# Window attention with two heads in the partition halves, units of 128 partitions, and the projection in the slot of its attention

## The edit

Scores now lie in three units per strip. Unit u holds heads u and u + 3, one in each partition half, for all 8 windows, so every pass of the softmax is over 128 partitions x 392 elements, and there are three of each where there were two over 588 (four of 294 for the bias). V stays as it comes from the product, two windows in the partition halves, and is moved in two passes over 128 partitions instead of eight over 64. The attention matmul contracts the 49 tokens of one window and writes 32 channels of one head. The transposed probabilities of a strip have three buffers instead of two. The projection of a strip, its residual and its statistics come in the slot of its last attention unit, one slot earlier than before, and the order on all engines is new. The convolution's weights and bias have two buffers, so the second norm of an image no longer waits for the convolution of the image before to end.

```diff
-LAG_STATS, LAG_NORM, LAG_SCORES, LAG_OUT, LAG_PROJ, LAG_CONV, LAG_TAIL = -10, -1, 1, 2, 3, 11, 12
+LAG_STATS, LAG_NORM, LAG_SCORES, LAG_OUT, LAG_CONV, LAG_TAIL = -10, -1, 1, 2, 11, 12
+UNITS = HEADS // 2
+PAIRS = WIN // 2
...
-        V = sb("V", [128, 2, WIN, 3, 64])
+        V = sb("V", [128, 2, PAIRS, CH])
...
-        PT = sb("PT", [128, 2, 3 * 2 * L])
+        PT = sb("PT", [128, UNITS, TOK])
...
+                p0, c0 = 64 * (hd // 3), w * L
+                return mm(psS[p0:p0 + L, hd % 3, c0:c0 + L], q[p:p + 32, r % 2, c0:c0 + L],
                           k[p:p + 32, r % 2, c0:c0 + L], start=True, stop=True)
...
+            def attend(n, r, u):
...
+                for pair in range(PAIRS):
+                    for top in range(2):
+                        hd = u + 3 * top
+                        o0, c0 = 32 * (hd % 4), (hd // 4) * (TOK // 2) + pair * L
+                        for w in range(2):
+                            last = mm(psO[o0:o0 + 32, w, c0:c0 + L], V[64 * w:64 * w + L, r % 2, pair, 32 * hd:32 * hd + 32],
+                                      PT[64 * w:64 * w + L, u, (2 * pair + top) * L:(2 * pair + top + 1) * L],
+                                      start=True, stop=True)
...
-                for w in range(2):
-                    for odd in range(2):
-                        src = psR[64 * w:64 * w + 64, place(n, r, 3 + i), 0:2 * CH].rearrange(
-                            "p (a q e d) -> p a q e d", a=2, q=3, e=2)[:, :, :, odd, :]
-                        dst = V[64 * odd:64 * odd + 64, r % 2, 4 * i + w:4 * i + w + 3:2, :,
-                                32 * odd:32 * odd + 32]
-                        A(dst, src, ACT.Copy).then_inc(v_out, 1)
...
+                A(V[:, r % 2, 2 * i:2 * i + 2, :].rearrange("p a c -> p (a c)"), psR[:, place(n, r, 3 + i), 0:2 * CH],
+                  ACT.Copy).then_inc(v_out, 1)
...
+                v_.tensor_tensor(sT[:, u, :], psS[:, u, 0:TOK], BM[:, int(r == STRIPS - 1), u, :],
+                                 ALU.add).then_inc(biased, 1)
...
+                v_.reduce_max(mx[:, u, :], sT[:, u, :].rearrange("p (w j) -> p w j", j=L), AX.X).then_inc(maxed, 1)
```

More of the change, by code:

```diff
@@ L45 @@
 MAIN_DRAIN, TAIL_DRAIN = 3, 2
-CONSTS = 8
+CONSTS = 11
 MAIN_STEP, TAIL_STEP = 2 * WS, 8
@@ L254, in x1tail, with attended, by_pair @@
             return grid(x1t, p0, p1, (n % 2) * (TAIL_ROWS * XW), TAIL_ROWS, r0, nr, c0, ncol)
+        def attended(tl):
+            p1, c0 = (128, 0) if tl == 0 else (64, TOK // 2)
+            return psO[0:p1, :, c0:c0 + TOK // 2].rearrange("p w (a i) -> p a w i", i=L)
+        def by_pair(v):
+            return v.rearrange("p (a w i) -> p a w i", w=2, i=L)
         def stage(t_img, r, lag):
@@ L401, in _, with score @@
             pe.wait_ge(psum_clear, 1)
-            def score(r, pair, w, hd):
+            def score(r, w, hd):
                 q, k = (qt, kt) if hd in (3, 4) else (qm, km)
-                p, c0, col = 32 * (3 if hd == 5 else hd % 3), (pair * 2 + w) * L, (hd // 3 * 4 + pair) * L
-                return mm(psS[64 * w:64 * w + L, hd % 3, col:col + L], q[p:p + 32, r % 2, c0:c0 + L],
+                p = 32 * (3 if hd == 5 else hd % 3)
+                p0, c0 = 64 * (hd // 3), w * L
+                return mm(psS[p0:p0 + L, hd % 3, c0:c0 + L], q[p:p + 32, r % 2, c0:c0 + L],
@@ L408, in score, with scores @@
                           k[p:p + 32, r % 2, c0:c0 + L], start=True, stop=True)
-            def scores(n, r, h):
+            def scores(n, r):
                 g = gidx(n, r)
-                if h == 0:
-                    pe.wait_ge(biased, upto(4, g - 1, 4))
-                else:
[L417 to L443, removed]
+                pe.wait_ge(qk_out, upto(4, g, 4))
+                pe.wait_ge(biased, upto(3, g - 1, 3))
@@ new lines, in scores @@
+                for w in range(WIN):
+                    done = score(r, w, 2)
+                    if w == WIN - 1:
+                        done.then_inc(group_scored, 1)
+                    score(r, w, 0)
+                    score(r, w, 1)
+                for w in (0, 1):
+                    score(r, w, 3)
+                    score(r, w, 4)
+                pe.wait_ge(group_scored, g + 1)
+                for w in range(2, WIN):
+                    done = score(r, w, 3)
+                    if w == WIN - 1:
+                        done.then_inc(s_done, 1)
+                    done = score(r, w, 4)
+                    if w == WIN - 1:
+                        done.then_inc(s_done, 1)
+                    score(r, w - 2, 5)
@@ new lines, in scores, with transpose_probs @@
+                score(r, WIN - 2, 5)
+                score(r, WIN - 1, 5).then_inc(s_done, 1)
+            def transpose_probs(n, r, u):
+                g = gidx(n, r)
+                pe.wait_ge(probs, upto(3, g, u + 1))
+                if u:
+                    pe.wait_ge(pt_out, upto(3, g, u))
+                else:
+                    pe.wait_ge(pt_out, upto(3, g - 1, 3))
+                for pair in range(PAIRS):
+                    c0 = (u * WIN + 2 * pair) * 64
+                    last = nc.tensor.transpose(psT[:, 0, pair * 128:pair * 128 + 128],
@@ L444, in transpose_probs @@
                                                P[:, r % 2, c0:c0 + 128], ident[:, :])
                 last.then_inc(pt_done, 1)
[L447 removed]
+            def attend(n, r, u):
                 g = gidx(n, r)
[L449 to L452 removed]
+                pe.wait_ge(pt_out, upto(3, g, u + 1))
+                if u == 0:
+                    pe.wait_ge(v_out, upto(2, g, 2))
                     pe.wait_ge(resid, upto(4, g - 1, 4))
[L455 to L461 removed]
+                for pair in range(PAIRS):
+                    for top in range(2):
[5 more added lines that the diff above has]
+                                      start=True, stop=True)
@@ L574, in slot @@
                 if live(*b):
+                    values(*b, 0)
+                if closes(*o1):
+                    averages(1, o1[0], 1, s)
+                if closes(*a1):
+                    averages(0, a1[0], 1, s)
+                if live(*s):
+                    attend(*s, 0)
+                    transpose_probs(*s, 1)
+                if live(*b):
                     values(*b, 1)
+                if live(*s):
+                    attend(*s, 1)
             schedule(slot)
@@ L700, in evacuate_o, with evacuate_pt @@
+            def evacuate_pt(n, r, u):
+                g = gidx(n, r)
+                act.wait_ge(pt_done, upto(3, g, u + 1))
+                if u == 0:
+                    act.wait_ge(av_done, upto(3, g - 1, 3))
+                src = psT[:, 0, :].rearrange("p (s i) -> p s i", i=64)[:, :, 0:L]
+                A(PT[:, u, :].rearrange("p (s i) -> p s i", i=L), src, ACT.Copy).then_inc(pt_out, 1)
             def evacuate_o(n, r, tl):
@@ L788, in slot @@
                 if live(*m):
+                    normalise(*m, 1)
+                if live(*b):
+                    evacuate_v(*b, 0)
+                if live(*m):
                     split(*m, 0)
                 if live(*s):
-                    exponentials(*s, 1)
+                    evacuate_pt(*s, 1)
                 if live(*m):
@@ L830, in tables @@
                 for row in range(2):
-                    for col in range(2):
-                        last = TT(BM[:, row, col, :].rearrange("p (h j) -> p h j", j=L), b0[:, :, :],
-                                  mk[:, row, col, :].unsqueeze(1).to_broadcast([128, HEADS, L]), ALU.add)
+                    for u in range(UNITS):
+                        TT(BM[:, row, u, 0:TOK - L].rearrange("p (w j) -> p w j", j=L),
+                           b0[:, u, :].unsqueeze(1).to_broadcast([128, WIN - 1, L]),
+                           mk[:, row, 0, :].unsqueeze(1).to_broadcast([128, WIN - 1, L]), ALU.add)
+                    last = TT(BM[:, row, :, TOK - L:TOK], b0[:, :, :],
+                              mk[:, row, 1, :].unsqueeze(1).to_broadcast([128, UNITS, L]), ALU.add)
                 last.then_inc(bias_table, 1)
@@ L908, in slot @@
                 if live(*s):
+                    centre(*s, 2)
                     normalise(*s, 0)
+                if live(*m):
+                    low(*m)
+                if live(*s):
+                    normalise(*s, 1)
+                if closes(*o1):
+                    power(1, o1[0])
+                if closes(*a1):
+                    power(0, a1[0])
                 if streamed(*c, TAIL_DRAIN):
                     add_products(*c, c[1] % 2 * 2 + 1)
-                if live(*s):
-                    centre(*s, 1)
-                if closes(*a1):
-                    power(0, a1[0])
                 if live(*m):
-                    low(*m)
+                    if live(*s):
+                        pool.wait_ge(probs, upto(3, gidx(*s), 2))
+                    if streamed(*c, TAIL_DRAIN):
+                        pool.wait_ge(conv_p, 8 * step(*c) + 4 * (c[1] % 2) + 4)
```

(106 more changed lines are left out.)

196 lines of the change are left out of this document (85 added, 111 removed).

## What the kernel has to compute

```python
# x: (64, 56, 56, 192); windows of 7x7 shifted by 3, six heads of 32 channels
def _L0_conv_ref(x, ...):
    xw = windows(roll(x, -3))                       # B, 64 windows, 49 tokens, 192
    qkv = (xw @ qkv_w + qkv_b)
    attn = einsum('bwihd,bwjhd->bwhij', q * HD**-0.5, k) + bias + mask
    attn = softmax(attn)
    out = einsum('bwhij,bwjhd->bwihd', attn, v)
    return roll(unwindow(out @ proj_w + proj_b), 3)
def _L1_conv_ref(x, w, b):                          # depthwise 3x3
    return conv(x, w, groups=192) + b
x = x + _L0_conv_ref(_gn(x), ...)                   # _gn: group norm, 32 groups
x = x + _L1_conv_ref(_gn(x), ...)
```

## Where the time went without the edit

| | before |
|---|---|
| time, median of 3 | 1116.45 us (1115.58 to 1127.83) |
| span of the profiled execution, slowest core | 1116.8 us |
| busy, whole span: PE, DVE, ACT, POOL | 954.2, 972.5, 863.0, 848.5 us |
| busy in 100 to 200 us: PE, DVE, ACT, POOL | 97.29, 77.00, 78.66, 51.13 us of 100 |
| busy in 400 to 600 us: PE, DVE, ACT, POOL | 179.29, 190.52, 165.30, 165.65 us of 200 |
| chain that ended last | PE 29%, DVE 28%, POOL 24%, issue 9%, ACT 7% |
| L460 PE, attention matmuls | 3072, 167.6 us busy, 234 ns each |
| L1002 DVE, sums | 128, 97.6 us, 762 ns each |
| L1011 DVE, reciprocals, 500 to 840 us | 42, 9.5 us, 227 ns each |

### Its profile

How to read it: one execution, slowest core, us unless ns; L and a number is a source line. 1 busy time by engine, 2 the same in 40 slices (tenths; PEclk the granted TensorE clock), 3 DMA queues, 4 the chain that set the end, 5 groups by cost and what they waited for, 6 DMA issues and landing times.

```text
span 1116.8 us, 31907 instructions; the slowest of 8 cores (1107.0 to 1116.8 us)
## 1 busy us (share of the span) xinstructions
PE 954.2 (85%) x13200; PEld 828.4 (74%) x13200; DVE 972.5 (87%) x1721; ACT 863.0 (77%) x1853; POOL 848.5 (76%) x659
## 2 busy tenths in 40 slices
PE   1699999988988888989889888888889889888663
PEld 1588888877877777877788777777778778777542
DVE  3256778899999999999999998999999989988898
ACT  1577788789878887888878897788878888788542
POOL 1445554898879996898869887798869988698755
PEclk9999999899989999899979999899999999899667
DMA  7400002000030003000030002100000000000001
GB/s 203 109 2 2 2 7 83 16 24 25 10 109 24 25 25 103 21 25 10 25 109 25 17 25 73 46 25 24 25 18 21 24 25 11 22 24 25 23 36 74
DMA packets 13249, 42.49 MB, mean 38 GB/s; under 512 B 1840, under 2 KB 6576, under 8 KB 12208
## 3 DMA queue, kind: packets, MB, share of 16 engines
q1 hardware_dynamic: 11936, 39.00, 10.5%
q10 hardware_dynamic: 1168, 1.45, 0.5%
HBM read 20.71 MB, written 19.73 MB: 36 GB/s over the span
## 4 chain that ended last, share of the span: by engine, by line
PE 29%; DVE 28%; POOL 24%; issue 9%; ACT 7%; DMA 2%; ACTq 0%; POOLq 0%; SPq 0%; DVEq 0%
PE psR L387 13%; POOL yt L886 12%; DVE ym L1178 10%; POOL sT L850 6%; PE psO L460 4%; PE psO L387 4%; PE psT L443 4%; PE psS L407 3%; DVE mx L993 3%; DVE sT L987 3%; POOL xml L865 2%; DVE sm L1002 2%; POOL xts L873 2%; ACT V L678 1%; POOL P L858 1%
## 5 line engine op out<-in xcount | busy, mean ns | idle before, releaser
L886 POOL TENSOR_TENSOR yt<-yt,prod 128x448 f32<-128x448 f32 (+1 forms) x240 | 337.9, 1408 | 25.1 <-ACT prod L744 6.3
L1178 DVE SCALAR_TENSOR_TENSOR ym<-x1m,weff,ym 128x784 f32<-128x784 f32 (+1 forms) x248 | 348.9, 1408 | 3.8
L858 POOL TENSOR_TENSOR P<-P,rc 128x588 f32<-128x588 f32 x128 | 169.6, 1325 | 84.2 <-DVE rc L1011 81.2
L850 POOL TENSOR_TENSOR sT<-sT,mx 128x588 f32<-128x588 f32 x128 | 178.3, 1393 | 72.0 <-DVE mx L993 71.7
L460 PE MATMUL psO<-PT,V 128*64 128x49 f32 x3072 | 167.6, 234 | 31.7 <-ACT PT L697 28.8
L460 PEld LDWEIGHTS psO<-PT,V 128*64 128x64 f32 x3072 | 139.7, 139 | 69.9 <-ACT PT L697 32.2
L678 ACT ACTIVATE V<-psR 64x192 f32<-64x192 f32 x512 | 165.5, 323 | 16.2 <-PE psR L387 5.2
L443 PE MATMUL psT<-ident,P 128*128 128x128 f32 x768 | 142.3, 296 | 5.9 <-ACT PT L697 3.2
L744 ACT ACTIVATE prod<-x1t,weff 128x448 f32<-128x448 f32 (+1 forms) x240 | 135.6, 631 | 13.4 <-POOL yt L886 12.8
L686 ACT ACTIVATE P<-sT 128x588 f32<-128x588 f32 x128 | 90.6, 707 | 63.6 <-POOL sT L850 62.6
L387 PE MATMUL psR<-xmh,wmh 128*128 128x400 f32 x192 | 88.8, 463 | 59.1 <-POOL xts L873 50.8
(11 more groups left out here) (127 smaller groups left out, 2490.0 us busy)
## 6 DMA issues: line engine op xcount, KB each, us to landing
Xm<-in_x SPq DMA_DIRECT2D x7, 1568.0 KB, 8.0
out<-ym SPq DMA_DIRECT2D x24, 392.0 KB, 2.4
Xt<-in_x SPq DMA_DIRECT2D x16, 392.0 KB, 9.9
out<-yt SPq DMA_DIRECT2D x23, 224.0 KB, 2.0
out<-ym SPq DMA_DIRECT2D x7, 420.0 KB, 2.6
Xm<-in_x SPq DMA_DIRECT2D x2, 784.0 KB, 12.3
out<-yt SPq DMA_DIRECT2D x7, 140.0 KB, 1.8
out<-Xm SPq DMA_DIRECT2D x2, 224.0 KB, 2.7
```

Of the source, the lines that this page charges most:

```text
L850: TT(v, v, per_head(mx[:, h, :]), ALU.subtract).then_inc(centred, 1)
L858: TT(v, v, per_head(rc[:, h, :]), ALU.mult).then_inc(probs, 1)
L886: TT(acc, acc, product(q, i), ALU.add).then_inc(conv_p, 1)
L1178: v_.scalar_tensor_tensor(out=y, in0=v, scalar=weff[:, 0, tap:tap + 1], in1=y, op0=ALU.mult, op1=ALU.add).then_inc(conv_m, 1)
```

## Measured

New time over old: 1.247, so slower.

The changed kernel takes 1393.99 us (median of 4 runs, 1392.25 to 1399.86); the kernel before took 1122.14 us in the runs beside it. The ratio is 1.247, 95% interval 1.2405 to 1.2534: a quarter slower, where 1100 us had been forecast. Some executions of these kernels are slower by some per cent, with the cores of a die at a lower granted clock; the ratios, and the times given for the experiments, leave them out, so that 1393.99 over 1122.14 is not quite 1.247.

The account below looks back on a forecast made before the run. It took VectorE as the bound after the first image (busy 190.5 of 200 us) and summed 1116 + 22 - 38 - 8 - 8 = 1084 us, plus about 16 for the new chain: 1100 us, 1065 to 1138 in 8 of 10 cases.

Parts of the forecast that it names:

- its extra passes: VectorE softmax: three passes replace two, plus a third reciprocal; about 0.35 us more a strip, 22 us over 64 strips.
- its idle time: VectorE's idle time, 0.77 us a strip: if most of it goes, 0.6 us a strip, 38 us come back.
- the new chain from attention to residual within one slot: Allowance added for this chain: about 16 us, half of what the idle time gave back.
- mostly waits: TensorE after the first image: mostly waits, so its smaller attention matmuls matter only in the first image.
- The early projection and doubled weights: Fill and eight image ends: about one slot of fill and some waits go, perhaps 8 us with the drain.
- TensorE's smaller matmuls and the first image: First image before the convolution, TensorE busiest (97%): smaller attention matmuls in different array parts may return about 8 us.
- The sizes of single instructions: VectorE passes: bias three times about 558 ns (was four of 441), maxima three at 550 (was two of 762).
- The eight V evictions: ScalarE: eight of 323 ns become two full ones, some 1.5 us a strip off an engine not the limit.
- The named way to the slower side: Convolution passes on VectorE: GpSimd beside all four, each 0.2 us longer, adds 51 us, about 1140 us; slower: 0.26.

## Review

### Why the prediction was wrong

**The step that failed.** The forecast took VectorE as the limit (190.5 of 200 us busy), added 22 us for its extra passes, took off 38 us of its idle time, and allowed 16 us for "the new chain from attention to residual within one slot". It added busy times and never followed the new order of the engines from one wait to the next. The term for the new chain, 16 us, was the one that failed: the loss is 277 us. The changed kernel is not bound by any engine: VectorE is busy 140.4 of 200 us (400 to 600 us), TensorE 160.2, GpSimd 131.5, and the time went from 1117 to 1394 us. VectorE's idle time did not shrink, it grew: its waits for the scores alone went from 29.1 to 260.6 us. That TensorE "mostly waits" was misread too: it was busy 179.3 of the same 200 us, and the chain that ended last in the kernel before was shared by TensorE, VectorE and GpSimd (29, 28 and 24%), so VectorE was not its only limit.

**The main cause.** It is one edge in the new order. GpSimd multiplies the second unit's probabilities only after it has made the low part of the next strip's input, what is left of it when ScalarE's rounded high part is taken off; the high part that this needs stands on ScalarE behind V's evacuation, V waits for TensorE's value matmuls, and these stand behind transposes that need GpSimd's first product. Each engine works in its order, so GpSimd stands about 3 us in every strip beside a product whose operands are ready, TensorE waits for that product (3.25 us in the strip at 758 us), and the next strip's scores come after it. From the first strip's output to the last a strip took 20.0 us on average instead of 15.6. With the high part moved ahead of V's evacuation on ScalarE, and nothing else, it took 16.8, and the kernel 1196.03 us (one run): 198 of the 277 us were this edge and what hangs on it. With the order changed on GpSimd instead, the product ahead of the low part, it took 1266.11 us. In the first image, where no convolution runs, a strip took 13.3 us before, 18.7 after the change and 13.35 with ScalarE's one instruction moved. The Trainium skill, "TensorE: Matmul & The Clock Gate", section "Architectural detail: the array is 16× 32×32, not 1× 128×128", states that the queues of ScalarE and VectorE are strictly first-in, first-out, and so is that of each of GpSimd's cores; the trace agrees, with a product that starts at 756.89 us, right behind the low part, and had its reciprocals at 752.98.

**What the clock added.** TensorE's granted clock fell to 0.50 (1.2 GHz) at the end of the 3.25 us wait, and the loop's matmuls ran at it: the scores took 3.13 us, where 1.72 us were measured at 1.00. Filling the wait with 36 unused matmuls per slot raised the mean granted clock from 0.787 to 0.965, above the 0.933 of the kernel before, and made the kernel 57 us faster, 1337.42 us: still 220 us over the kernel before, with 3 us of waiting for the high part left in each strip. So the clock is a part of the price, of at least 57 us if the unused work saves nothing else, and not the main cause. It came back by itself once the edge was gone, to 1.00 in the first image and for the most part, to 0.907, over the whole run. The Trainium skill, the same page, section "What's actually happening", says that the throttled clock is the resting state and that activity releases it; the fall at the end of the wait agrees with that.

**The early projection and doubled weights.** They were to save about 8 us at the image ends. No run shows such a saving, or either of the two by itself. What the runs show is a price of the new order there: with the main edge gone VectorE still waited 73 us for TensorE's averages, in the same slot, where the kernel before waited 2.0. Moving these steps later on VectorE took the waits to 5.5 us and the time to 1175.59 us, 20 us less; the wait for the attention output grew by 41 us at the same time.

**TensorE's smaller matmuls and the first image.** About 8 us were to be gained in the first image; with the edge a strip there takes 5.4 us longer, and without it as long as before, so that nothing was gained. The attention's smaller matmuls kept TensorE busy for less time, 132.1 us for 6144 of them instead of 167.6 for 3072. The score matmuls, as many as before, went from 114.2 to 187.2 us (time in which at least one ran), and to 127.9 with ScalarE's one instruction moved: most of this growth went with the edge and its low clock. At a clock of 1.00, in the first image, they took 20.2 ns each with that instruction moved and 18.1 in the kernel before, about 13 us over 6144 of them. Another order of the score matmuls, which finishes one unit halfway, gave no gain (1398.57 us); the order of the kernel before was not tried.

**What held.** The sizes of single instructions: 559 ns for a bias pass (558 forecast) and 561 for maxima (550). In busy time the extra passes of bias, maxima, sums and reciprocals came to 34 us, where 22 had been added. The eight V evictions became two of 484 ns; what that saves is shown by no run, and as V's evacuation stands on the loop, it was not work off the path. The named way to the slower side, GpSimd beside all four convolution passes at 1140 us, did not happen: the pass got shorter, from 1408 to 1197 ns in the mean. The sum behind that figure does not come out either: 51 us on top of 1100 are 1151.

**What stays open.** 59 us over the kernel before. They do not lie in the first image, where a strip took 13.2 us in the run that took 1175.59 us (79.4 us over 6). In that run GpSimd still waited 72.1 us for the high part and 20.3 for the tail's input, where the kernel before waited 32.5 and 5.0. The second wait has the same form as the main edge: GpSimd's last product stands behind the tail's low part, which needs ScalarE's work behind the evacuation of unit 1's transposes, and these need GpSimd's second product. No run tests what this edge costs. How long such a wait is depends on all that stands ahead: when unit 0's exponentials were moved to the front of ScalarE's order, and its sums forward on VectorE, on top of the repair, the wait for the high part rose from 49.8 to 220.0 us and the kernel from 1196.03 to 1253.05 us. But the sum of this wait alone does not set the time: the changed kernel has 197.1 us of it and takes 1393.99.

### What to carry to other kernels

When a change gives several in-order engines a new order, follow one unit of work through all of them in that order, from each instruction to the one it waits for and to the one that stands ahead of it in its queue, until you come back to the start; a strip cannot take less than that loop, whatever the busy shares say. In the trace such a loop shows as waits that come once in every strip, with all engines below their former share, and as "issue" in the chain between two instructions of one engine: look there for what the second one stands behind. Before laying a loss to a new layout, move the one instruction that closes the loop, and see what a stretch with the least other work then takes.

### What was not expected of the hardware

In both strips looked at, TensorE's clock fell at the end of its wait for GpSimd's second product: at 758 us after a wait of 3.25 us, and at 737.70 us after waits of only 1.13 and 1.92 us with 0.55 us of work between them. It came back late: it was 0.50 from 737.70 to 747.57 us, although TensorE was at work all that time. That made unused work profitable: 36 added matmuls a slot saved 57 us.

At the same clock of 0.50 a block of 96 score records took 3.13 us, 32.6 ns each, where the kernel before took 1.16 us for 48, 24.2 ns each; at 1.00, in the first image, the two orders lie closer, 20.2 ns (with ScalarE's one instruction moved) and 18.1. That with the heads reordered the block stayed at 3.09 us leaves the reason open.

GpSimd's product over 128x392 took 1.58 us at 756.89 and 0.85 at 762.74, both of one strip; a convolution pass of VectorE ran beside the longer one, and nothing on VectorE beside the shorter. That the one is the reason for the other was not tested.
